# Adjacency applied tile by tile: GpSimd scatters the local sums seven tiles behind instead of four, and the second application's tiles are loaded in two halves

## What was changed

Three things are changed. In the first application GpSimd issues the scatter of tile m - 7 behind the gather of tile m, where it was m - 4; the rest of the scatters follow the loop. In the second application each tile is loaded as two transfers, 25 and 24 of the 49 blocks of each half of the columns (`j`). The first transfer of tile m waits only until TensorE has used that part of tile m - 2 (`s_first`), the second until it has used all of it; TensorE waits for the second (`s_late`) in the middle of the tile. Some semaphores are merged to make room for the new ones (`s_kw` into `s_pre`, `s_cnt` into `s_zero`, `s_t1` and `s_bn` into `s_tail`).

```diff
+WHALF = [(0, NT // 2 + 1), (NT // 2 + 1, NT)]
+ROWS_LAG = 7
...
+        s_first, s_late = sem("s_first"), [sem(f"s_late{k}") for k in range(2)]
...
                 sp.wait_ge(s_free, 2)
                 for m in range(MT):
-                    if m >= 2:
-                        sp.wait_ge(s_ap, MT + m - 1)
-                    sp.dma_start(adj[:, m % 2, :, :].rearrange("p k n -> p (k n)"), adj_d[m]).then_inc(s_adj[m % 2], 16)
+                    for h, (a, z) in enumerate(WHALF):
+                        if m >= 2:
+                            if h == 0:
+                                sp.wait_ge(s_first, m - 1)
+                            else:
+                                sp.wait_ge(s_ap, MT + m - 1)
+                        sp.dma_start(adj[:, m % 2, :, :].rearrange("p (j w) n -> p j w n", j=2)[:, :, a:z, :].rearrange("p j w n -> p j (w n)"),
+                                     adj_d[m].rearrange("p (j w n) -> p j w n", j=2, w=NT)[:, :, a:z, :].rearrange("p j w n -> p j (w n)"))\
+                          .then_inc((s_adj, s_late)[h][m % 2], 16)
...
-                    if m >= 4:
-                        local_rows(0, m - 4)
+                    if m >= ROWS_LAG:
+                        local_rows(0, m - ROWS_LAG)
...
-                    for m in range((MT - 4) * (1 - x_), MT):
+                    for m in range((MT - ROWS_LAG) * (1 - x_), MT):
                         local_rows(x_, m)
...
                     if x == 0:
                         pe.wait_ge(s_ev, NG * (m + 1))
-                    else:
-                        pe.wait_ge(s_adj[m % 2], 16 * (TILES_OF[m % 2] + m // 2 + 1))
...
                 for k in range(KC * part // of, KC * (part + 1) // of):
                     w, j = k // 2, k % 2
+                    if x == 1 and j == 0 and w in (0, WHALF[1][0]):
+                        if w:
+                            last.then_inc(s_first, 1)
+                            pe.wait_ge(s_late[m % 2], 16 * (m // 2 + 1))
+                        else:
+                            pe.wait_ge(s_adj[m % 2], 16 * (TILES_OF[m % 2] + m // 2 + 1))
```

More of the change, by code:

```diff
@@ L259, in gnn_kernel @@
         s_c, s_ld, s_w, s_wp, s_wc, s_wd = (sem(n) for n in ("s_c", "s_ld", "s_w", "s_wp", "s_wc", "s_wd"))
-        s_kw, s_kd, s_dve, s_pre, s_zero = (sem(n) for n in ("s_kw", "s_kd", "s_dve", "s_pre", "s_zero"))
+        s_kd, s_dve, s_pre, s_zero = (sem(n) for n in ("s_kd", "s_dve", "s_pre", "s_zero"))
         s_src = sem("s_src")
-        s_h, s_cum, s_cnt, s_end, s_r0, s_free = (sem(n) for n in (
-            "s_h", "s_cum", "s_cnt", "s_end", "s_r0", "s_free"))
+        s_h, s_cum, s_end, s_r0, s_free = (sem(n) for n in (
+            "s_h", "s_cum", "s_end", "s_r0", "s_free"))
         s_endg = [sem(f"s_endg{q}") for q in range(Q)]
@@ L272, in gnn_kernel @@
         s_in, s_tr, s_tc, s_mm, s_po = (sem(n) for n in ("s_in", "s_tr", "s_tc", "s_mm", "s_po"))
-        s_tb, s_td, s_t1, s_bn, s_mi, s_mid, s_sc = (sem(n) for n in (
-            "s_tb", "s_td", "s_t1", "s_bn", "s_mi", "s_mid", "s_sc"))
+        s_tb, s_td, s_tail, s_mi, s_mid, s_sc = (sem(n) for n in (
+            "s_tb", "s_td", "s_tail", "s_mi", "s_mid", "s_sc"))
         s_nat, s_kl, s_key, s_nT, s_nC, s_hts, s_bd, s_ev, s_ap, s_vc, s_vs = (sem(n) for n in (
@@ L348, in _ @@
             sp.dma_start(prev_i[0:1, 1:half], dst[0:half - 1].rearrange("(a n) -> a n", a=1)).then_inc(s_pre, 16)
-            sp.wait_ge(s_kw, 1)
+            sp.wait_ge(s_pre, 5 * 16 + 1)
             for h in range(2):
@@ L519, in _ @@
                         sp.dma_start(eT[part * F:part * F + F, 0, 0:BLK - SKIP],
-                                     total_d[OVER // BLK, F:P, part * BLK + SKIP:(part + 1) * BLK]).then_inc(s_t1, 16)
+                                     total_d[OVER // BLK, F:P, part * BLK + SKIP:(part + 1) * BLK]).then_inc(s_tail, 16)
                     continue
@@ L1022, in _ @@
                     mm(ph[:, 0:NT], hot_lo[:, 0, 0, :], hot_hi[:, 0, 0, :], start=False, stop=True, skip_group_check=True).then_inc(s_h, 1)
-                    pe.wait_ge(s_cnt, 1)
+                    pe.wait_ge(s_zero, 3)
                     mm(ph[:, 64:64 + NT], tri[:, :], cnt[:, :], start=True, stop=True)
@@ L1037, in _ @@
                                       start=True, stop=True)
-                    last.then_inc(s_bn, 1)
+                    last.then_inc(s_tail, 1)
                 elif p == MSG:
@@ L1392, in _ @@
             link(V.memset(keep_w[0:1, H // P + OVER:H // P + OVER + 1], 0.0))
-            dve.sem_inc(s_kw, 1)
+            dve.sem_inc(s_pre, 1)
             link(TS(lo_i, cur_i, P - 1, None, ALU.bitwise_and))
@@ L1690, in counts @@
                 link(V.tensor_copy(cnt[:, :], ph[:, 0:NT]))
-                dve.sem_inc(s_cnt, 1)
+                dve.sem_inc(s_zero, 1)
                 dve.wait_ge(s_cum, 1)
@@ L1972, in _ @@
             edge_pass(STAT)
-            dve.wait_ge(s_t1, 32)
+            dve.wait_ge(s_tail, 32)
             link(V.bn_stats(stats[:, NB + 1, :], eT[:, 0, 0:BLK - SKIP]))
@@ L1977, in _ @@
             dve.sem_inc(s_p2s, 1)
-            dve.wait_ge(s_bn, 1)
+            dve.wait_ge(s_tail, 33)
             link(V.tensor_copy(nrow[:, 0, 0:4], ph[:, 0:4]))
```

## What the kernel has to compute

```python
def _gcn_conv(x, src, dst, W, b, num_nodes):
    h = x @ W
    loops = jnp.arange(num_nodes, dtype=src.dtype)
    s, d = jnp.concatenate([src, loops]), jnp.concatenate([dst, loops])
    deg = jax.ops.segment_sum(jnp.ones_like(d, dtype=h.dtype), d, num_segments=num_nodes)
    dinv = jnp.where(deg > 0, jax.lax.rsqrt(deg), 0.0)
    msg = h[s] * (dinv[s] * dinv[d])[:, None]
    return jax.ops.segment_sum(msg, d, num_segments=num_nodes) + b

h = jax.nn.relu(_gcn_conv(x, src, dst, W1, b1, n))
return _gcn_conv(h, src, dst, W2, b2, n)
```

## The kernel as it stood

| | |
|---|---|
| median of three runs | 10762.31 us (10761.59 to 10765.0) |
| profiled execution | 10770.62 us |
| its span | 10768.9 us |
| PE busy | 5555.5 us (52%) |
| DVE busy | 6624.7 us (62%) |
| POOL busy | 6998.2 us (65%) |
| first application, 2277 to 3023 us of the span | 746 us: PE 588.80, DVE 612.50, POOL 297.44 busy |
| second application, 3085 to 3459 us | 374 us: PE 330.50, DVE 28.80, POOL 33.40 busy |

### Profiler output for the unedited kernel

The page is one execution under the profiler, slowest core; times in us unless marked ns, Lnnn a source line. Parts: engine busy times, 40 slices in busy tenths (PEclk is TensorE's granted clock), DMA queues, the critical chain, the costliest instruction groups (busy, mean ns, idle before and its releaser), DMA issues.

```text
span 10768.9 us, 124090 instructions
## 1 busy us (share of the span) xinstructions
PE 5555.5 (52%) x33901; PEld 4489.6 (42%) x33999; DVE 6624.7 (62%) x9196; ACT 2252.0 (21%) x3204; POOL 6998.2 (65%) x7048
## 2 busy tenths in 40 slices
PE   4566666457777566666654433333333433333333
PEld 3444444357777454545432213333333333333333
DVE  6777777888831455555568865555555555555556
ACT  1111111146620011111138841111111111111111
POOL 6777777523411777777765546777777577777774
PEclk8877777678989788888865555666556665555556
DMA  8777777423466677777756634555555345555552
GB/s 180 197 196 194 200 193 197 121 114 153 165 242 270 209 231 240 233 239 234 238 196 203 201 112 104 123 126 124 126 124 125 82 119 124 125 124 126 124 126 69
DMA packets 2332510, 1784.10 MB, mean 166 GB/s; under 512 B 1805237, under 2 KB 1977018, under 8 KB 2322746
## 3 DMA queue, kind: packets, MB, share of 16 engines
q1 hardware_dynamic: 759943, 879.12, 24.9%
q10 hardware_dynamic: 1356944, 617.91, 21.0%
q0 software_dynamic: 215456, 284.72, 11.5%
HBM read 921.34 MB, written 861.11 MB: 166 GB/s over the span
## 4 chain that ended last, share of the span: by engine, by line
POOL 54%; issue 22%; DVE 8%; DMA 6%; PE 4%; ACT 4%; SPq 1%; ACTq 1%; POOLq 0%; DVEq 0%
POOL arena L592 51%; DMA arena<-near_d,dlo 2%; ACT arena L1103 2%; DMA feat<-adj_d 2%; PE ph L914 2%; POOL feat L684 2%; DVE obuf L1881 1%; POOL sum_d L625 1%; ACT obuf L1073 1%; DMA arena<-in_x_dram,idx_src 1%; ACTq L1076 1%; DVE neg L1881 1%; ACT arena L1105 1%; ACT arena L1109 1%; PE pn L898 0%
## 5 line engine op out<-in xcount | busy, mean ns | idle before, releaser
L592 POOL DMA_INDIRECT arena<-table_d,idx_src x3136 | 2960.2, 944 | 1122.1 <-issue 955.0
L756 PE MATMUL pn<-work,wblk 128*128 128x128 f32 x3136 | 1049.5, 438 | 2387.7 <-DMA arena<-table_d,idx_src 2387.7
L756 PEld LDWEIGHTS pn<-work,wblk 128*128 128x128 f32 x3136 | 837.8, 327 | 2526.7 <-issue 1841.6
L592 POOL DMA_INDIRECT arena<-in_x_dram,idx_src x1568 | 1494.8, 953 | 514.7 <-issue 470.7
L592 POOL DMA_INDIRECT arena<-tsrc_d,idx_src x1568 | 1480.4, 944 | 477.7 <-issue 477.7
L1365 DVE TENSOR_SCALAR idx_src<-src_all 128x8 int32 (+1 forms) x784 | 142.8, 183 | 2320.7 <-PE pn L757 1590.6
L757 PE MATMUL pn<-ident,arena 128*128 128x128 f32 x4704 | 1373.5, 391 | 0.0
L757 PEld LDWEIGHTS pn<-ident,arena 128*128 128x128 f32 x4704 | 1174.8, 306 | 0.0
L1463 DVE STREAM_TRANSPOSE arena<-work 128x512 f32<-128x512 f32 x1568 | 990.8, 679 | 98.4 <-DVE work L1424 98.4
L1424 DVE TENSOR_TENSOR_SCAN work<-keep,work,pn 128x512 f32<-128x512 bf16 x588 | 752.5, 1280 | 247.1 <-PE ph L769 202.5
L746 PE MATMUL pn<-work,weT 128*128 128x512 f32 x784 | 549.3, 790 | 667.9 <-DMA arena<-tsrc_d,idx_src 638.8
(11 more groups left out here) (402 smaller groups left out, 11149.6 us busy)
## 6 DMA issues: line engine op xcount, KB each, us to landing
runs_d<-arena ACTq DMA_DIRECT2D x2352, 192.0 KB
adj_d<-feat SPq DMA_DIRECT2D x37, 3136.0 KB, 10.7
feat<-adj_d SPq DMA_DIRECT2D x37, 3136.0 KB, 11.0
seed_d<-nothing SPq DMA_DIRECT2D x392, 256.0 KB
arena<-seed_d SPq DMA_DIRECT2D x392, 256.0 KB, 7.0
attr<-in_edge_attr_dram SPq DMA_DIRECT2D x392, 256.0 KB
feat<-total_d SPq DMA_DIRECT2D x196, 512.0 KB
keep<-keep_d SPq DMA_DIRECT2D x588, 128.0 KB
```

The lines of the kernel that those rows point to most:

```text
L592: g.indirect_dma_start(out=to, out_offset=None, in_=table, in_offset=bass.IndirectOffsetOnAxis(ap=idx, axis=0))\
L756: mm(to, wblk[:, PNA.index(p), j, :], feat_to[u], start=True, stop=False, skip_group_check=True)
```

## Forecast, written ahead of the run

VectorE, waiting for gathers, was taken to bound the first application, and TensorE, waiting for tile loads, the second. 10,762 - 110 - 44 = 10,608 us, predicted as 10,610 us, range 10,565 to 10,675.

## On the chip

The kernel now needs 1.7% less time.

The kernel after took 10,574.67 us (median of four runs, 10,570.0 to 10,586.76), the one before 10,763.65 us: a ratio of 0.9826, with a 95% interval of 0.9809 to 0.9843. The profiled span is 10,568.4 us, 200.5 us shorter. In the text, the first stage runs from the first product with an adjacency tile (L914 before, L927 after) to the first one of the second application, and the second stage from there to the start of its last product. The first stage went from 808.0 to 673.3 us, the second from 372.7 to 309.9 us. These 134.7 + 62.8 = 197.5 us are nearly all of the difference.

What follows compares the result with a forecast made beforehand.

Steps and rivals of the forecast that it cites:

- both terms: The two forecast savings: 110 us in the first application from gather waits, 44 us in the second from loading halves.
- The late gather, its cause and its price: First application: gather issued behind the waiting scatter of tile m-4, both slowed by VectorE; about 18 waits of 7.2 us, 130 us.
- I leave a few waits: 110 us: First application: two GpSimd operations of 7 to 8 us just fit 17.0 us a tile, so 110 of 130 us saved.
- Halves let a load begin half a product earlier: Second application: loading halves starts loads half a product earlier and keeps DMA queues full; 44 us saved.
- They will not both be reached: about 330 us: Second application: floors of 305 us for TensorE and 295 us for DMA are too near each other; about 330 us.
- Every second tile runs in 9.91 us behind a wait: Second application before the change: every second tile takes 9.91 us behind a 1.95 us wait, the others 8.25 us.
- The way to a slower kernel: First application: descriptors written late, 18 more gather waits of 7.2 us; halves gain nothing; 10,890 us, slower given 0.03.

## Afterwards

### Why the prediction was right, and where its steps were off

The main cause of the measured gain (10,763.65 to 10,574.67 us) is that two waits for data are gone, each in the stage that the change touched. In the first application the gather of near edges is no longer issued late: 16 waits of VectorE, 115.9 us, became none, and with them went 14.5 us in which VectorE stood for TensorE, whose clock was 0.50 behind such a wait. The stage went from 808.0 to 673.3 us. In the second, TensorE no longer waits for whole tiles: 42.5 us of waits in 21 places became none, and with them went the slow tiles at a lower clock. That stage went from 372.7 to 309.9 us. With the lag of seven alone the kernel took 10,666.41 us beside 10,770.13 us, with the second application left as it was at 369.6 us.

The forecast was 10,610 us, in a range of 10,565 to 10,675. The measured time is inside it, but both terms were too small, by 25 and by 19 us, and the time came out 10 us above the lower end. That the same kernel, measured again, took 10,617.7 us, close to the forecast, is luck: the first application gave 92.5 us where 110 were forecast, because late gathers had come back, and the second 63.3 where 44 were forecast, and the two misses nearly cancel.

- **The late gather, its cause and its price.** Forecast: GpSimd issues the gather behind a scatter that waits for local sums, both operations are then held up by a busy VectorE, and the 18 waits of 7.2 us, 130 us, would nearly all go. The cause was right. The price was not quite: there were 16 waits and 115.9 us, and the rest up to 130.4 us was the time in which VectorE stood for a TensorE at a lower clock, which the forecast did not have. Two short VectorE operations with one SBUF input, added to each tile with the lag left at four, cut the waits from 115.9 to 44.0 us and the kernel to 10,692.51 us. The same two with two inputs left 116.0 us of waits, at 10,780.4 us.
- **"I leave a few waits: 110 us".** In the first measurement's profile there was none, and the stage gave 134.7 us, so the term was 25 us too small. When the same kernel was measured again (10,617.7 us, ratio 0.9858) there were five, 36.2 us, and the stage gave 92.5 us. The term lies between the two, but the prediction's reason, that two operations of 7 to 8 us just fit into 17.0 us, is not what decides. In step with VectorE, they took 3.67 and 8.02 us and left GpSimd 5 us idle in each tile of 16.96 us. A wait comes when one operation gets through at none of the short one-input operations of VectorE and is held for 29 to 42 us.
- **"Halves let a load begin half a product earlier".** This step was wrong in its weight. With both halves issued only when the whole tile whose space they take had been used, the second application still took 313.4 us. With the early start kept and TensorE waiting for both halves before a tile, it took 332.8 us. Most of the gain comes without the early start, once TensorE asks for the second half only in the middle of a tile. No run loads two halves without either, so what the split by itself gives is not shown.
- **"They will not both be reached: about 330 us".** The floors of 305 us for TensorE and 295 us for the DMA were read rightly, but their being so close to each other cost nothing. TensorE was busy 310.22 of 310.3 us at a clock of 0.99 while the DMA engines were 96% busy. The stage gave 62.8 us where 44 were forecast.
- **"Every second tile runs in 9.91 us behind a wait".** That was read from two tiles. Of the 37 tiles 11 took 9.6 to 10.7 us, at a lower clock in part, and waits of 2.31 and 2.46 us stood ahead of tiles of 8.26 us; what makes a tile slow is not shown. After, every tile behind the first takes 8.34 us from start to start, and the 42.5 us of waits and about 18 us of slower tiles (an estimate: 11 tiles at 9.6 to 10.7 us against 8.25) are together near the 62.8 us.
- **The way to a slower kernel**, GpSimd starved so that every gather is late, did not come about. Its mechanism is real all the same: it is what makes the single late gathers.

The Trainium skill, in "SBUF — State Buffer", section "Who interferes with whom", says that a VectorE instruction with two SBUF inputs contends with a GpSimd instruction that reads SBUF, and that one with a single input outside the modes that use both ports does not. The pair of runs with one or two inputs agrees with it (2.65 and 2.07 us against 7.49 and 7.93 us for the scatter and the gather). The scatter held for 41.94 us past four one-input operations shows that such an operation does not let GpSimd through every time.

### What to carry to other kernels

When GpSimd issues transfers in program order, put the one that others need soonest ahead of those that wait for late results, by enough tiles that nothing in front of it blocks. Look at how long its operations take beside a saturated VectorE: those of 7 to 8 us that take 1 us elsewhere are being held up, and two short one-input VectorE operations a tile in the right place can be worth more than they cost (70.6 us of that stage here). When an engine waits for a large load, first let it wait for the first half only and for the second where it is used. Issuing the load earlier is the smaller part once that is done (3.5 of 62.8 us here).

### What the runs showed of the hardware that was not expected

- GpSimd's indirect DMA operations, about 1 us of work, got through beside back-to-back two-input VectorE operations 0.9 to 1.0 us after a one-input operation began, or 0.8 to 0.9 us after VectorE stopped. In the profile whose first stage took 673.3 us this held for every gather and scatter from 2304 to 2885 us.
- At times one such operation got through at none of them and ended only when VectorE stopped, after 28.9 or 41.9 us in the kernels with a lag of seven. It began no later against VectorE than others that got through. This came about every 110 to 130 us in four of the five profiled executions with a lag of seven and never in the other. What sets it off is open; no run here separates it.
- TensorE began again at a granted clock of 0.50 after the 7.9 us in which it had stood behind a late gather, and was at 1.00 from 7.5 us after VectorE's restart on.
- While tiles were loaded into SBUF, the DMA engines moved 373 GB/s over 310 us, and 393 GB/s in a window of 9 us, at a DMA share of 0.96 and 1.0:

```profile
2995.00:3004.00 9.00, 9.00 (x110) 8.98 (x108) 0.78 (x3) 0.87 (x3) 0.98 (x1) 1.00 1.00 393
```
